# GpSimd's instruction order: the slot-list scatters of the router spread between other work

### What is the reference?

```python
x = x + attn(layernorm(x))           # 16 heads over a shared latent of 72, causal
x = x + birwkv(layernorm(x), ctx)    # sigmoid(r) * wkv, two scans over the context
t = layernorm(x).reshape(-1, 256)    # 2048 tokens
weights, chosen = sparsemixer(t @ router_w.T)   # the two best of 8 experts
for e in range(8):
    h = silu(t @ w_gate[e].T) * (t @ w_up[e].T)
    out += dense_w[:, e:e+1] * (h @ w_down[e].T)
x = x + out
```

### What was edited?

Only GpSimd's table differs, from the steps around N.13 to the first expert loads. No step is added or left out. Where four or more r4 steps (of two scatters each) stood between two N steps, now one or two stand there; r4.0.0.4.1.0 stands well earlier, before N.48; r4.1.0.4.0.0 stands ahead of N.56 instead of behind it; half of the r4.2 steps stand ahead of N.60; gtk.0 and gtk.1 now stand ahead of N.62, and rs.3.3.0.2 behind gw.0.2 and the gathers lxg.0 and lxg.1.

```diff
 GPSIMD_STEPS = """
 ...
-    N.38 N.39 wa.3.0 rs.2.1.0.4 N.40 N.41 N.42 N.43 x2.1.0.0.0 x2.1.0.2.0 w6.3.1 N.44 r4.0.0.4.0.0 N.45 rs.3.1.0.4 xb.4 r4.0.0.4.0.2 N.46 N.47 w7.3.1
-    N.48 N.49 xb.5 xb.6 xb.7 N.50 N.51 N.52 wa.3.1 rs.2.2.0.4 x2.2.0.0.0 x2.2.0.2.0 N.53 N.54 r4.0.0.4.1.0 rs.3.2.0.4 N.55 N.56 r4.0.0.4.1.2
-    r4.1.0.4.0.0 N.57 N.58 r4.1.0.4.0.2 r4.1.0.4.1.0 r4.1.0.4.1.2 N.59 N.60 N.61 r4.2.0.4.0.0 r4.2.0.4.0.2 r4.2.0.4.1.0 r4.2.0.4.1.2 rs.2.3.0.2 N.62
-    gtk.0 gtk.1 gw.0.0 rs.3.3.0.2 N.63 gw.0.1 lxg.0 gw.0.2 gtk.2 lxg.1 rs.2.3.2.2 rs.3.3.2.2 lxg.2 lxg.3 lxg.4 r4.3.0.4.0.0 r4.3.0.4.0.2 r4.3.0.4.1.0
+    N.38 N.39 wa.3.0 rs.2.1.0.4 N.40 N.41 N.42 N.43 N.44 x2.1.0.0.0 x2.1.0.2.0 w6.3.1 r4.0.0.4.0.0 rs.3.1.0.4 N.45 xb.4 r4.0.0.4.0.2 N.46 xb.5 xb.6
+    xb.7 N.47 r4.0.0.4.1.0 N.48 N.49 N.50 N.51 w7.3.1 N.52 rs.2.2.0.4 wa.3.1 x2.2.0.0.0 x2.2.0.2.0 N.53 N.54 N.55 rs.3.2.0.4 r4.0.0.4.1.2 r4.1.0.4.0.0
+    N.56 r4.1.0.4.0.2 N.57 r4.1.0.4.1.0 N.58 r4.1.0.4.1.2 N.59 r4.2.0.4.0.0 r4.2.0.4.0.2 N.60 r4.2.0.4.1.0 N.61 r4.2.0.4.1.2 rs.2.3.0.2 gtk.0 gtk.1
+    N.62 N.63 gw.0.0 gw.0.1 lxg.0 lxg.1 gw.0.2 rs.3.3.0.2 rs.2.3.2.2 gtk.2 rs.3.3.2.2 lxg.2 lxg.3 lxg.4 r4.3.0.4.0.0 r4.3.0.4.0.2 r4.3.0.4.1.0
 ...
```

More of the change, by code:

```diff
@@ L270 @@
     rs.1.0.0.4 q.0.0 rs.1.1.0.4 w6.0.0 w7.0.0 N.0 wa.0.0 w6.0.1 N.1 N.2 N.3 w7.0.1 xb.2 xb.3 N.4 N.5 N.6 xb.0 rs.1.2.0.4 N.7 N.8 N.9 wa.0.1 N.10
-    w6.1.0 w7.1.0 N.11 N.12 wa.1.0 w6.1.1 N.13 N.14 xb.1 rs.1.3.0.4 w7.1.1 N.15 N.16 N.17 N.18 N.19 wa.1.1 w6.2.0 N.20 w7.2.0 N.21 wa.2.0 w6.2.1 N.22
-    rs.2.0.0.4 N.23 N.24 x2.0.0.0.0 x2.0.0.2.0 N.25 N.26 rs.3.0.0.4 N.27 N.28 N.29 N.30 w7.2.1 N.31 N.32 N.33 N.34 N.35 wa.2.1 N.36 w6.3.0 N.37 w7.3.0
-    N.38 N.39 wa.3.0 rs.2.1.0.4 N.40 N.41 N.42 N.43 x2.1.0.0.0 x2.1.0.2.0 w6.3.1 N.44 r4.0.0.4.0.0 N.45 rs.3.1.0.4 xb.4 r4.0.0.4.0.2 N.46 N.47 w7.3.1
-    N.48 N.49 xb.5 xb.6 xb.7 N.50 N.51 N.52 wa.3.1 rs.2.2.0.4 x2.2.0.0.0 x2.2.0.2.0 N.53 N.54 r4.0.0.4.1.0 rs.3.2.0.4 N.55 N.56 r4.0.0.4.1.2
-    r4.1.0.4.0.0 N.57 N.58 r4.1.0.4.0.2 r4.1.0.4.1.0 r4.1.0.4.1.2 N.59 N.60 N.61 r4.2.0.4.0.0 r4.2.0.4.0.2 r4.2.0.4.1.0 r4.2.0.4.1.2 rs.2.3.0.2 N.62
-    gtk.0 gtk.1 gw.0.0 rs.3.3.0.2 N.63 gw.0.1 lxg.0 gw.0.2 gtk.2 lxg.1 rs.2.3.2.2 rs.3.3.2.2 lxg.2 lxg.3 lxg.4 r4.3.0.4.0.0 r4.3.0.4.0.2 r4.3.0.4.1.0
+    w6.1.0 w7.1.0 N.11 N.12 wa.1.0 N.13 w6.1.1 N.14 N.15 xb.1 rs.1.3.0.4 N.16 w7.1.1 N.17 N.18 N.19 wa.1.1 w6.2.0 N.20 w7.2.0 N.21 wa.2.0 w6.2.1 N.22
+    rs.2.0.0.4 N.23 N.24 x2.0.0.0.0 x2.0.0.2.0 N.25 N.26 rs.3.0.0.4 N.27 N.28 N.29 w7.2.1 N.30 N.31 N.32 N.33 N.34 N.35 wa.2.1 N.36 w6.3.0 w7.3.0 N.37
+    N.38 N.39 wa.3.0 rs.2.1.0.4 N.40 N.41 N.42 N.43 N.44 x2.1.0.0.0 x2.1.0.2.0 w6.3.1 r4.0.0.4.0.0 rs.3.1.0.4 N.45 xb.4 r4.0.0.4.0.2 N.46 xb.5 xb.6
+    xb.7 N.47 r4.0.0.4.1.0 N.48 N.49 N.50 N.51 w7.3.1 N.52 rs.2.2.0.4 wa.3.1 x2.2.0.0.0 x2.2.0.2.0 N.53 N.54 N.55 rs.3.2.0.4 r4.0.0.4.1.2 r4.1.0.4.0.0
+    N.56 r4.1.0.4.0.2 N.57 r4.1.0.4.1.0 N.58 r4.1.0.4.1.2 N.59 r4.2.0.4.0.0 r4.2.0.4.0.2 N.60 r4.2.0.4.1.0 N.61 r4.2.0.4.1.2 rs.2.3.0.2 gtk.0 gtk.1
+    N.62 N.63 gw.0.0 gw.0.1 lxg.0 lxg.1 gw.0.2 rs.3.3.0.2 rs.2.3.2.2 gtk.2 rs.3.3.2.2 lxg.2 lxg.3 lxg.4 r4.3.0.4.0.0 r4.3.0.4.0.2 r4.3.0.4.1.0
     r4.3.0.4.1.2 ao.0 lxg.5 ao.1 lxg.6 lxg.7 ao.2 lxg.8 lxg.9 ao.3 lxg.10 ao.4 lxg.11 ao.5 lxg.12 ao.6 ao.7 lxg.13 ao.8 lxg.14 ao.9 lxg.15 ao.10
```

### What does the profiler show before the change?

The page is one execution under the profiler, slowest core; times in us unless marked ns, Lnnn a source line. Parts: engine busy times, 40 slices in busy tenths (PEclk is TensorE's granted clock), DMA queues, the critical chain, the costliest instruction groups (busy, mean ns, idle before and its releaser), DMA issues.

```text
span 564.3 us, 10363 instructions
## 1 busy us (share of the span) xinstructions
PE 505.0 (89%) x3448; PEld 438.8 (78%) x3448; DVE 364.2 (65%) x740; ACT 329.7 (58%) x947; POOL 319.9 (57%) x277
## 2 busy tenths in 40 slices
PE   0789999999999999999989987999999999999680
PEld 0677687788778877788866756898999999999570
DVE  2598787698667578573778837997787785630000
ACT  4378766775667566656466346865767676541210
POOL 3549477574635174487267773586666676463432
PEclk9999999999999999999999998999999999999995
DMA  6622232131322222211353157947879889999410
GB/s 204 211 79 68 78 98 79 47 102 41 108 79 81 78 87 81 66 50 36 106 144 83 41 133 268 303 123 199 232 227 245 230 248 268 274 242 298 100 10 0
DMA packets 53219, 76.82 MB, mean 136 GB/s; under 512 B 10173, under 2 KB 41662, under 8 KB 52838
## 3 DMA queue, kind: packets, MB, share of 16 engines
q1 hardware_dynamic: 43322, 65.09, 36.8%
q0 software_dynamic: 9040, 10.93, 10.0%
q10 hardware_dynamic: 804, 0.15, 0.1%
HBM read 49.28 MB, written 9.49 MB: 104 GB/s over the span
## 4 chain that ended last, share of the span: by engine, by line
PE 46%; DMA 15%; DVE 11%; POOL 10%; issue 8%; ACT 6%; SPq 1%; POOLq 0%; ACTq 0%; DVEq 0%
PE P L770 15%; DMA out<-Y,TK 10%; PE P L850 7%; PE P L833 6%; PE PO L878 6%; POOL xs L1738 5%; PE PO L770 4%; PE P L841 3%; ACT EB L1085 3%; POOL EB L1695 2%; POOL out L1779 2%; PE P L829 2%; DVE arena L1340 2%; DMA arena<-wd 1%; DVE cxa L1345 1%
## 5 line engine op out<-in xcount | busy, mean ns | idle before, releaser
L1695 POOL TENSOR_TENSOR EB<-EB,small 128x512 f32<-128x512 f32 x64 | 72.0, 1137 | 89.0 <-DVE small L1303 88.8
L1085 ACT ACTIVATE EB<-P,small 128x128 f32<-128x128 f32 x256 | 90.3, 376 | 28.6 <-DVE small L1299 19.4
L1779 POOL DMA_INDIRECT out<-Y,TK x39 | 67.5, 1731 | 61.4 <-ACT Y L1179 36.6
L770 PE MATMUL P<-GT,WF 128*128 128x256 f32 x768 | 97.7, 287 | 3.6 <-DVE GT L1234 1.8
L770 PEld LDWEIGHTS P<-GT,WF 128*128 128x128 f32 x768 | 94.8, 195 | 4.4 <-DVE GT L1234 2.9
L833 PEld LDWEIGHTS P<-KT,qT 72*128 72x128 f32 x512 | 67.1, 191 | 6.8 <-issue 2.9
L850 PE MATMUL P<-PT,V 128*72 128x512 f32 x128 | 66.1, 598 | 4.8 <-DVE ZT L1314 4.7
L1314 DVE COPY ZT<-P 72x512 f32<-72x512 f32 x64 | 43.2, 675 | 40.7 <-PE P L850 40.7
L1090 ACT ACTIVATE PT<-P 128x512 f32<-128x512 f32 x64 | 38.5, 602 | 52.6 <-PE P L841 51.2
L833 PE MATMUL P<-KT,qT 72*128 72x128 f32 x512 | 67.7, 275 | 0.5 <-DMA qT<-qP 0.5
L878 PE MATMUL PO<-Ow,zP 128*128 128x256 f32 x270 | 64.3, 379 | 0.0
(11 more groups left out here) (235 smaller groups left out, 929.8 us busy)
## 6 DMA issues: line engine op xcount, KB each, us to landing
WR<-wf SPq DMA_DIRECT2D x27, 512.0 KB, 4.8
arena<-wf SPq DMA_DIRECT2D x24, 512.0 KB, 5.2
qT<-qP SPq DMA_DIRECT2D x72, 128.0 KB
WS<-wf SPq DMA_DIRECT2D x12, 512.0 KB, 7.1
zP<-ZT SPq DMA_DIRECT2D x80, 72.0 KB
zP<-ZT SPq DMA_DIRECT2D x80, 36.0 KB
X<-x SPq DMA_DIRECT2D x4, 512.0 KB, 5.6
cxa<-ctxin SPq DMA_DIRECT2D x4, 512.0 KB, 4.6
```

The lines of the kernel that those rows point to most:

```text
L770: r = e.matmul(o, lt(a), rt_(b), start=start and n == 0, stop=stop and n == 2, skip_group_check=skip)
L1085: e.activation(EB[i][:, j, :], S[:, 128 * j:128 * j + 128], ACT.Exp, bias=NM[i][:, j:j + 1], accum_out=SM[i][:, j:j + 1]).then_inc(s_exp, 1)
L1695: e.tensor_tensor(EB[i][:, :, :], EB[i][:, :, :], SM[i].unsqueeze(2).broadcast_to([128, 4, 128]), ALU.mult).then_inc(s_prob, 1)
L1779: e.indirect_dma_start(outr, bass.IndirectOffsetOnAxis(ap=TK[:, j, a_, 0:1].bitcast(i32), axis=0), Y[j % 2][:, a_, :], None, bounds_check= ...
```

### What were the times without the change?

| what | value |
|---|---|
| time, median of 3 runs (lowest to highest) | 572.25 us (563.76 to 573.4) |
| profiled execution: time, span | 565.97 us, 564.3 us |
| TensorE matmul busy | 505.0 us (89%) |
| VectorE busy | 364.2 us (65%) |
| ScalarE busy | 329.7 us (58%) |
| GpSimd busy | 319.9 us (57%) |
| scatters of slot lists, 32 | 35.3 us, 1104 ns each |
| N on GpSimd, 64 | 72.0 us, 1137 ns each |
| chain that ended last: TensorE, DMA, VectorE, GpSimd | 46%, 15%, 11%, 10% |

### What was expected?

The prediction took TensorE to set the pace, with GpSimd bounding it in spots; -2.5 + 1.8 + 1.4 us at a power, plus later N steps, made +1 to +2 us, given as 570 us, range 561 to 576 us.

### Faster or slower?

The kernel now needs 1.2% more time.

The changed kernel takes 572.39 us (median of 10 runs, 571.49 to 575.72); the kernel before, in 10 runs now, 567.61 us (563.61 to 573.4). The ratio is 1.0115, with a 95% interval from 1.0079 to 1.0151: some 6.5 us slower (0.0115 of 567.61). The first three runs of the kernel before, with their median of 572.25 us, had lain high. Ratios here leave out runs that lie more than 1.5% above the fastest run of their kernel, which in this comparison only the kernel before had (three of ten), so the plain medians lie 4.8 us apart and not 6.5. Instructions and engines are the same; only GpSimd's order differs.

The account below looks back on a forecast made before the run.

Parts of the forecast that it names:

- the last part: GpSimd's order from rs.2.3.0.2 on: list loads ahead of N.62 were said to have slack in the output products; no cost given.
- Where the change acts: About 260 to 345 us: TensorE sets the pace, nearly always busy; GpSimd bounds it only in spots.
- The scatters in the middle: GpSimd's scatters spread between N steps: one step forward saves 2.5 us, waits add 1.8 and 1.4, about +0.7 us.
- Two waits for the router's weights: GpSimd waiting at the second and third groups' scatters, put at 1.8 and 1.4 us.
- The power at the end of this part: A norm's power on GpSimd at 326.11 us, behind the third group's last scatters, expected about 0.7 us later.
- The gap of 2.43 us behind the power: TensorE idle after VectorE's late copy, which waits for GpSimd's power; expected to stay at 2.43 us.
- the sum: For the power at 326.11 us: -2.5 + 1.8 + 1.4, about +0.7 us; in all +1 to +2 us expected.
- The head: GpSimd's product wa.3.1 and power rs.2.2.0.4, swapped by the change; the prediction gave this no term.

### Why was the prediction wrong?

The changed order of GpSimd made the kernel 1.15% slower (interval 0.79% to 1.51%), about 6.5 us. The main cause: three separate waits on TensorE's path, 0.7 + 1.4 + 1.8 = 3.9 us from the second group's ranks to the transposes tx.3.3.0.2 behind attention (0.3 us of the 1.4 go with a lower clock). The traces show these waits: the last one is there in all five kernels with the last part changed (17.60 to 18.95 us for that stretch) and in none of the four without it (16.17 to 16.61). That they make the greater part of the time rests on fewer runs: with all three parts put back at once the same way was 0.65 us longer than before instead of 3.9, and the time came down from 1.0115 to 1.005 of the kernel before (1.0009 to 1.0091, which overlaps with the interval of the whole change). Against it stands that with 49 extra matmuls in TensorE's idle time both kernels took 576 us, though the changed one's way was 3.6 us longer in the traces; each median there is known to 0.6%.

- **Where the change acts: right.** TensorE sets the pace from 260 to 345 us, and GpSimd reaches it through single waits.
- **The scatters in the middle: right in mechanism, and mostly in size.** Two waits for the router's weights were put at 1.8 and 1.4 us and measured 1.48 and 1.35. Transposes were expected to wait up to 2.3 us for the N step behind scatters; in the changed kernel with the product wa.3.1 alone put back, where TensorE had its full clock at that spot, they waited 2.00 us. The power at the end of this part was expected 0.7 us later from this part; from the third group's logits on it came 1.4 us later, and 0.3 us later with the scatters in lumps again, so 1.1 us were theirs. One row was misread: the scatter at 299.24 us is the first group's last, as each step has two; the second group's first stands at 300.51 us and shows no wait for the router's weights, so before the change there was none. The gap of 2.43 us behind the power was expected to stay; it shrank to 1.56 us, as TensorE reached it later.
- **The last part: the step that failed.** The prediction said that the list loads moved ahead of N.62 have slack in the output products, and put the whole part at nothing. The N steps behind the loads did have slack. But the loads wait until the scatters have landed, and GpSimd now stood idle for 2.31 us there (0.69 before). The issue of the first expert's second piece of weights, 4.3 us later (2.9 of them from the parts ahead), and a norm's power moved behind the gathers, 12.2 us later, had no slack: VectorE takes the weights first, 1.1 us late by this part, and the power right behind them, another 0.7 us late, as GpSimd took 1.64 us for it instead of 0.74 beside VectorE's step with the weights. TensorE sat idle for 1.93 us at transposes that followed on the work ahead of them before. With this part alone put back, the stretch went from 18.22 to 16.17 us (16.39 before). This 1.8 us was missing from the sum.
- **The head: not in the sum.** The product wa.3.1 was moved behind a power that VectorE waits for. It then ran beside VectorE's next operation, of 128x4 elements, and that took 1.24 us instead of 0.17. The next copy came late, and TensorE lost 0.7 us. The Trainium skill, GPSIMD Engine Reference, section 8, says that GpSimd shares its SBUF interfaces with VectorE and that VectorE's operations in a 2-port mode or with two SBUF inputs contend with it. The trace agrees that the two hold each other up, but does not show in which mode this operation, of one input, ran: with the two steps swapped that operation took 0.17 us, and the one that then ran beside the product went from 0.17 to 0.91 us.
- **The predicted number: wrong side.** The text reasoned +1 to +2 us and then gave 570 us, below the median of 572.25 us it was compared with. It set the point between the ends of a spread from three runs instead of adding the sum to a median; seven more runs moved that median to 567.61 us. The range of 561 to 576 us holds the time, but it would have held either sign.

What stays open is the rest: some 2.6 us of the 6.5 are not in the three waits. It may go with TensorE's granted clock: 0.969 on average in the changed kernel's 12 runs, 0.974 in 36 runs of the kernel before. Within the kernel before the time follows the clock: of these 36, the seven with a clock of 0.980 or more average 565.7 us, the eleven with 0.970 or less 572.4 us. By a straight line through the 36, an estimate, 0.969 instead of 0.974 goes with some 2.2 us, about the size of the rest; whether the clock is its cause is not shown. But the falls to 1.2 GHz came in the old order of the scatters too (at 304 to 312 us, with the scatters in lumps), and 49 filling matmuls in TensorE's idle time left the mean clock of the kernel before at 0.968. The order up to N.52, which no run put back, is not excluded either. The Trainium skill, TensorE: Matmul & The Clock Gate, Part 1, says that the gate sets the clock by how busy TensorE has been; no run here shows which idle time that was, and filling the nearest did not help. Why the change has more of the falls is not settled, nor why the swap of wa.3.1 alone ran at 577.09 us.

### What carries over to other kernels?

When steps of an in-order engine are moved, list every step that ends up later, not only the ones the move is about, and ask of each who waits for it next; here an issue of weights and a small power, moved back with the list loads, cost 1.8 us, more than all the spread scatters (1.1 us). GpSimd's elementwise work can have a price in the step that VectorE does at the same moment, so a product is better not put right behind the step that sets VectorE free. And where single runs of one kernel spread by 8 us, take the clock of each run into account before two traces are compared.

### What did the runs show of the hardware?

- The granted clock goes with much of the spread: two runs of one and the same kernel gave 563.13 us at 0.981 and 571.13 us at 0.969.
- More work for TensorE in its gaps did not keep its clock up. The kernel before with the fill took 568.5 us at 0.979 in the profiled run, and 576.35 us at 0.969 in another.
- An operation of 128x4 elements on VectorE can take 0.90 to 1.24 us instead of 0.17 while GpSimd multiplies 128x512 elements. The kernel before has such places too: an operation of 128x64 elements took 2.65 us there, at 311.79 us, instead of 0.23, beside two such products.
- The other way round, GpSimd's power of 128x2 elements took 1.42 to 1.77 us instead of 0.74 in the five traces where VectorE ran a step of two 128x1024 inputs beside it.
